# Copies, row splits and weight splits moved within the second half's routing rounds

## The edit

Copying a product into the stash becomes a step of its own, `keep`, with a place of its own in the list; the rule for which engine copies becomes `kept_by_act`. In the rounds, copies, weight splits and row transpositions get new places, and ahead of the rounds some steps change order, with fewer filler matmuls. Batch 14's `normed` becomes a step of the list: GpSimd takes one half and VectorE the other, where GpSimd took both. The first row fetch becomes a step too.

```diff
--- before.py
+++ after.py
@@ -62,55 +62,73 @@
 SINKHORN_AT = B - 5
 
 
+EARLY = 4
+
+
+def of_raw(at):
+    return at // M, at % M
+
+
 def window_steps():
 
-    yield from (("fc", 1, 13), ("values", 1, 15), ("sums", 0, 15), ("fc", 0, 14), ("x2T", 0, 13), ("warm", 4, 0),
-                ("x2", 1, 13), ("logits", 0, 13), ("fc", 1, 14), ("x2T", 1, 13), ("warm", 4, 0), ("x2", 0, 14),
-                ("logits", 1, 13), ("warm", 2, 0), ("x2T", 0, 14), ("turn", 0, 0), ("x2", 1, 14), ("logits", 0, 14),
-                ("warm", 9, 0), ("x2T", 1, 14), ("normed", 0, 15), ("turn", 0, 1), ("logits", 1, 14), ("fetch", 1, 0),
-                ("fc", 0, 15), ("fc", 1, 15), ("raw", 0, 0), ("w1", 1, 0), ("x2", 0, 15), ("raw", 0, 1), ("x2T", 0, 15),
-                ("w1", 1, 1), ("x2", 1, 15), ("raw", 0, 2), ("logits", 0, 15), ("x2T", 1, 15), ("raw", 0, 3),
-                ("logits", 1, 15), ("turn", 1, 0))
-    at = 4
-
-    def raw_step(at):
-        if M <= at + 6 < M * RAW:
-            yield "w1", (at + 6) // M, (at + 6) % M
-        if at % M in (3, 5) and at // M + 1 < RAW:
-            yield "turn", at // M + 1, at % M // 4
-            if at % M == 5 and at // M + 2 < RAW:
-                yield "fetch", at // M + 2, 0
-        yield "raw", at // M, at % M
-
+    yield from (("fc", 1, 13), ("values", 1, 15), ("sums", 0, 15), ("x2T", 0, 13), ("warm", 4, 0), ("logits", 0, 13),
+                ("normed", 0, 14), ("fc", 0, 14), ("x2", 1, 13), ("x2T", 1, 13), ("fc", 1, 14), ("fetch", 0, 0),
+                ("x2", 0, 14), ("logits", 1, 13), ("warm", 2, 0), ("x2T", 0, 14), ("x2", 1, 14), ("logits", 0, 14),
+                ("turn", 0, 0), ("warm", 6, 0), ("x2T", 1, 14), ("normed", 0, 15), ("turn", 0, 1), ("logits", 1, 14),
+                ("fetch", 1, 0), ("fc", 0, 15), ("fc", 1, 15), ("raw", 0, 0), ("x2", 0, 15), ("raw", 0, 1), ("x2", 1, 15),
+                ("keep", 0, 0), ("x2T", 0, 15), ("w1", 1, 0), ("raw", 0, 2), ("keep", 0, 1), ("logits", 0, 15),
+                ("x2T", 1, 15), ("w1", 1, 1), ("raw", 0, 3), ("logits", 1, 15), ("turn", 1, 0))
+    at = EARLY
     for n in range(SINKHORN):
         yield "shift", n, 0
-        yield from raw_step(at)
+        yield ("raw", *of_raw(at))
+        yield ("w1", *of_raw(at + 6))
         yield "sum", n, 0
-        yield from raw_step(at + 1)
-        yield "to_n", n, 0
+        if n == 0:
+            yield ("keep", *of_raw(at - 2))
+            yield ("keep", *of_raw(at - 1))
+        yield ("raw", *of_raw(at + 1))
+        yield ("keep", *of_raw(at))
         if n >= 2:
             yield "w0", 0, 2 * n - 4
-        yield from raw_step(at + 2)
+        yield "to_n", n, 0
+        yield ("keep", *of_raw(at + 1))
+        for k in range(3):
+            e, m = of_raw(at + k)
+            if m in (3, 5) and e + 1 < RAW:
+                yield "turn", e + 1, m // 4
+                if m == 5 and e + 2 < RAW:
+                    yield "fetch", e + 2, 0
+        yield ("raw", *of_raw(at + 2))
+        for k in range(1, 3):
+            if at + 6 + k < M * RAW:
+                yield ("w1", *of_raw(at + 6 + k))
         yield "norm", n, 0
         if n >= 2:
             yield "w0", 0, 2 * n - 3
+        yield ("keep", *of_raw(at + 2))
         if n < SINKHORN - 1:
             yield "to_e", n, 0
         at += 3
     yield "affinity", 0, 0
-    first = at
-    while at < M * RAW:
-        yield from raw_step(at)
-        at += 1
-        if (at - first) % 2 == 0 and (at - first) // 2 <= 4:
-            yield "activate", 0, (at - first) // 2 - 1
+    for n in range(M * RAW - at):
+        if at + n + 6 < M * RAW:
+            yield ("w1", *of_raw(at + n + 6))
+        yield ("raw", *of_raw(at + n))
+        yield ("keep", *of_raw(at + n))
+        if n in (1, 3, 5, 7):
+            yield "activate", 0, n // 2
     yield from (("slots", 1, 0), ("out", 0, 0), ("out", 0, 1), ("activate", 0, 4), ("out", 0, 2), ("activate", 0, 5),
                 ("out", 0, 3), ("activate", 0, 6), ("out", 0, 4), ("turn", RAW, 0), ("activate", 0, 7), ("out", 0, 5),
                 ("turn", RAW, 1), ("out", 0, 6), ("out", 0, 7))
 
 
-def late(e, m):
-    return M * e + m >= 4 + 3 * SINKHORN
+def kept_by_act(e, m):
+
+    at = M * e + m
+    if at < EARLY:
+        return at % 2 == 0
+    return at >= EARLY + 3 * SINKHORN or (at - EARLY) % 3 == 0
 
 
 def in_a(b, t):
@@ -549,6 +567,7 @@
 
             def fetch_rows(e):
                 if e == 0:
+                    pool.wait_ge(slots_kept[0], 1)
                     for t in range(T):
                         pool.wait_ge(x2_stored[t], 16 * HALF)
                 if e >= 2:
@@ -588,9 +607,6 @@
                     if i == B - 1:
                         for m in range(2):
                             split_w1_lo(2 * c + m)
-            normalise(B - 2)
-            pool.wait_ge(slots_kept[0], 1)
-            fetch_rows(0)
             for step, part, b in window_steps():
                 if step == "x2":
                     inv_std2(b, part)
@@ -802,7 +818,7 @@
                     take_values(b, part)
                 elif step == "turn":
                     round_rows(part, b)
-                elif step == "raw" and (b % 2 == 0 or late(part, b)):
+                elif step == "keep" and kept_by_act(part, b):
                     keep_raw(part, b)
                 elif step == "activate":
                     activate(b)
@@ -1359,8 +1375,9 @@
             def keep_raw(e, m):
                 if e == 0 and m == 1:
                     dve.wait_ge(x_bias_done, B)
+                    dve.wait_ge(xc_lo_done, B)
                 dve.wait_ge(raw_done, M * e + m + 1)
-                dve.tensor_copy(stash[e][:, m, :], hidden_ps[m % 2][:, :]).then_inc(raw_kept[1], 1)
+                dve.tensor_copy(stash[e][:, m, :], hidden_ps[m % 2][:, :]).then_inc(raw_kept[m % 2], 1)
 
             def number_rows():
                 dve.wait_ge(numbered, 1)
@@ -1434,7 +1451,7 @@
                                       ALU.mult).then_inc(normed, 1)
                 elif step == "turn":
                     split_rows(part, b)
-                elif step == "raw" and b % 2 == 1 and not late(part, b):
+                elif step == "keep" and not kept_by_act(part, b):
                     keep_raw(part, b)
                 elif step == "affinity":
                     for r in range(CAP // 8):
```

## The program it belongs to

```python
x = x + tanh(g_xattn) * xattn(ctx, ctx, layernorm(x))        # feature maps, softmax, fc_w, fc_b
# experts, on layernorm(x), each batch of 256 tokens by itself:
t = (x @ gate_query.T).T / exp(log_temp)                     # 16 experts x 256 tokens
for _ in range(6):                                           # the rounds
    t = t - logsumexp(t, axis=-2)                            # over experts
    t = t - logsumexp(t, axis=-1)                            # over tokens
gates, idx = top_k(exp(t), 64)                               # per expert
h = gelu(x[idx] @ w1[e] + b1[e])                             # 64 x 1024
out[idx] += gates * (h @ w2[e] + b2[e])
x = x + tanh(g_ffn) * out
```

## Baseline

| of the profiled execution | us |
|---|---|
| its own time | 1144.63 |
| span of the core | 1142.8 |
| TensorE (PE) busy | 1087.8 (95%) |
| ScalarE (ACT) busy | 711.6 (62%) |
| GpSimd (POOL) busy | 661.2 (58%) |
| VectorE (DVE) busy | 540.5 (47%) |

### Its profile

How to read it: one execution, slowest core, us unless ns; L and a number is a source line. 1 busy time by engine, 2 the same in 40 slices (tenths; PEclk the granted TensorE clock), 3 DMA queues, 4 the chain that set the end, 5 groups by cost and what they waited for, 6 DMA issues and landing times.

```text
span 1142.8 us, 24005 instructions
## 1 busy us (share of the span) xinstructions
PE 1087.8 (95%) x9238; PEld 944.8 (83%) x9238; DVE 540.5 (47%) x1045; ACT 711.6 (62%) x1306; POOL 661.2 (58%) x666
## 2 busy tenths in 40 slices
PE   8999999999987699998999999999999999999996
PEld 7777777777775578888899999999999999999996
DVE  5556566588744554554534333343334333343332
ACT  4565656666524567776676666666666666666654
POOL 3234443433454756775787667765777667765744
PEclk9999999999999999999999999999999999999999
DMA  3122222211353323444554434443444435443423
GB/s 92 32 80 77 80 81 80 77 48 63 95 149 92 111 74 88 99 98 86 107 102 94 102 84 92 100 94 88 94 87 106 94 86 94 94 100 85 83 33 38
DMA packets 110321, 98.94 MB, mean 87 GB/s; under 512 B 12800, under 2 KB 104064, under 8 KB 110208
## 3 DMA queue, kind: packets, MB, share of 16 engines
q1 hardware_dynamic: 85632, 63.82, 18.7%
q0 software_dynamic: 24576, 33.57, 17.7%
HBM read 71.92 MB, written 25.43 MB: 85 GB/s over the span
## 4 chain that ended last, share of the span: by engine, by line
PE 54%; issue 3%; DVE 2%; ACT 2%; POOL 1%; POOLq 0%; ACTq 0%
PE ex_hidden_ps L1733 24%; PE out_ps L1741 14%; PE first_bank L1741 13%; PE ex_xT_ps L1719 2%; DVE h_lo L1697 2%; POOL out_x L1612 1%; ACT h_hi L1661 0%; ACT hidden L1653 0%; ACT o_rows L1644 0%; ACT hidden L1656 0%; POOL w_lo L1593 0%; POOLq L1533 0%; ACT w_hi L1633 0%; DVE o_sum L1690 0%; ACT ex_x_hi L1637 0%
## 5 line engine op out<-in xcount | busy, mean ns | idle before, releaser
L1697 DVE TENSOR_TENSOR h_lo<-hidden,h_hi 128x512 fp32r<-128x512 f32 x248 | 211.8, 856 | 421.9 <-ACT h_hi L1661 421.8
L1653 ACT ACTIVATE hidden<-ex_hidden_ps,consts 128x512 f32<-128x512 f32 x224 | 154.1, 688 | 186.4 <-PE ex_hidden_ps L1733 177.7
L1593 POOL TENSOR_TENSOR w_lo<-w_in,w_hi 128x512 fp32r<-128x512 f32 x120 | 172.4, 1467 | 155.1 <-ACT w_hi L1633 154.6
L1612 POOL DMA_INDIRECT out_x<-o_rows,slot_row x128 | 207.4, 1620 | 52.3 <-issue 33.4
L1733 PE MATMUL ex_hidden_ps<-ex_x_hi,w_hi 128*128 128x512 f32 x448 | 181.1, 404 | 0.9 <-PEq L153 0.9
L1733 PE MATMUL ex_hidden_ps<-ex_x_lo,w_hi 128*128 128x512 f32 x448 | 177.5, 396 | 0.0
L1733 PE MATMUL ex_hidden_ps<-ex_x_hi,w_lo 128*128 128x512 f32 x448 | 175.5, 392 | 0.0
L1661 ACT ACTIVATE h_hi<-hidden 128x512 fp32r<-128x512 f32 x248 | 156.9, 633 | 22.8 <-ACT hidden L1656 0.4
L1741 PE MATMUL out_ps<-w_hi,h_hi 128*128 128x256 f32 x512 | 144.6, 283 | 5.9 <-DVE h_lo L1697 5.9
L1741 PE MATMUL out_ps<-w_hi,h_lo 128*128 128x256 f32 x512 | 144.7, 283 | 0.0
L1741 PE MATMUL out_ps<-w_lo,h_hi 128*128 128x256 f32 x512 | 144.6, 282 | 0.0
(11 more groups left out here) (216 smaller groups left out, 2276.9 us busy)
## 6 DMA issues: line engine op xcount, KB each, us to landing
w_in<-in_w SPq DMA_DIRECT2D x272, 128.0 KB, 2.2
recip_rows<-slot_index_scratch SPq DMA_DIRECT2D x64, 128.0 KB, 2.7
x_in<-in_x SPq DMA_DIRECT2D x16, 256.0 KB, 2.7
x_scratch<-x SPq DMA_DIRECT2D x32, 128.0 KB, 1.7
out_x<-x_out SPq DMA_DIRECT2D x16, 256.0 KB, 2.2
x_rows<-x_scratch,slot_row POOLq DMA_INDIRECT x128, 2.8
recip_rows<-in_w SPq DMA_DIRECT2D x16, 128.0 KB, 2.3
b<-in_b SPq DMA_DIRECT2D x16, 128.0 KB, 3.5
```

Of the source, the lines that this page charges most:

```text
L1593: pool.tensor_tensor(w_lo[e % 2][:, m, :], w_in[m % W_RING][:, :], w_hi[e % 2][:, m, :].bitcast(F32), ALU.subtract).then_inc(w_done, 1)
L1612: pool.indirect_dma_start(out=dram["out"], out_offset=bass.IndirectOffsetOnAxis(ap=slot_row[:, e, TS * h + t:TS * h + t + 1], axis=0), in_ ...
L1653: act.activation(hidden[q % 2][:, :], hidden_ps[f % 2][:, :], ACT.Gelu_apprx_tanh, bias=consts[:, e, m:m + 1]).then_inc(gelu_done, 1)
L1697: dve.tensor_tensor(h_lo[q % 4][:, :], hidden[q % 2][:, :], h_hi[q % 4][:, :].bitcast(F32), ALU.subtract).then_inc(h_done, 1)
```

## Timing with the edit

Run time stayed within half a per cent, down by 0.43%.

The changed kernel takes 1137.76 us (median of 21 runs, 1136.07 to 1141.53); the kernel before took 1142.02 us in 21 runs beside it. The ratio is 0.9957, 95% interval 0.9947 to 0.9968: 4.3 us in the difference of the medians.

What follows compares the result with a forecast made beforehand. No one engine was taken to bound the changed parts: TensorE waits on chains through other engines. Opening 5.5 plus rounds 4 minus first round 2.5 gave 7 us less, 1142.7 to about 1136 us, range 1131 to 1141.

Steps and rivals of the forecast that it cites:

- Time won ahead of it should stay won: After the rounds: TensorE's work keeps its order, so time won before it should last to the end; no size of its own.
- Opening, 5.5 us forecast: Ahead of the rounds: TensorE's waits for batches 14 and 15 shrink or go, together 5.5 us less.
- 2.5 at batch 14's first projection: Opening: normalising on two engines starts the projection about 1.2 us earlier, other steps hide most of its 2.9 us wait; 2.5 counted.
- 3.0 at the normalised rows of batch 15: Opening: the 3.0 us go, as batch 15's inverse deviations no longer stand behind the weight split GpSimd waited 4.48 us for.
- Rounds, 4 us forecast: Six rounds: delays such as a 0.69 us copy move behind the chain; over five rounds 4 of 12.0 us of waits go.
- row splits ahead of the norm: Rounds: named as counting against the gain, since splits of rows still stand ahead of the norm; no size given.
- First round, 2.5 us forecast as a cost: First round: copies of steps 2 and 3 come after the sum, TensorE's next two products and the transposition wait, about 2.5 us.
- The way to the slower side: All six rounds: later copies hold TensorE as in the first, 15 us lost against 9.5 won, about 1148 us; slower 0.07.

## Review

### Why the time fell inside the range, and for another reason

The forecast was 1136 us, 7 us less, all of it from the list of steps; measured were 1137.76 us and 4.3 us. The direction and the range held, the account of them did not: that the time lies in the range is in good part luck.

**The main cause** of the measured gain is a collision in the expert stage that the change did not touch and only happened to remove. In the kernel before, ScalarE starts one rounding (`h_hi`, at 520.21 us) 0.37 us behind its activation, elsewhere about 0.10. VectorE's subtraction of the low part, `h_lo`, then comes 0.27 us later than in the changed kernel, counted from the start of a scatter on GpSimd. It takes 4.18 us in place of 0.69 while GpSimd runs two weight splits; TensorE waits 3.0 us for `o_sum`, VectorE's next work, and its next 18 matmuls take 1.8 us more at a granted clock of 0.63. The gap belongs to a place in ScalarE's program: the change made that program three instructions shorter, and the gap fell on others. Two runs show it both ways. With the lists of the kernel before and six idle instructions added to ScalarE's program, the kernel took 1136.93 us against 1142.64 (ratio 0.9951, 0.9934 to 0.9969). With the changed lists and three such instructions, which puts the rounding back on the same place, gap and wait came back and the time was 1143.25 against the same 1142.64 us (ratio 1.0007, 0.9993 to 1.0020).

In all eight traces of this case the duration of that `h_lo` goes with its start: 4.18 us in the three where it starts about 0.5 us behind the scatter, 0.69 us in the five where it starts about 0.2 us behind it. On the collision itself, the Trainium skill, "SBUF — State Buffer", section "Who interferes with whom", says that a VectorE instruction with two inputs in SBUF contends with a GpSimd instruction that reads SBUF, that the shared port pair is an exclusive lock, and that the order of issue decides which of the two blocks. The traces agree that the two contend: `h_lo` has two such inputs, and when late it ended just behind the splits (525.06 and 524.50 us). GpSimd's spans are rough, so which of the two took the port first is not read from them.

**"Time won ahead of it should stay won", since TensorE's order after the rounds is kept:** this step failed. The stage behind the list, from the transposition of the slots on TensorE to the end, changed by 4.8 us (728.8 to 724.0 us), more than the list's own 2.1 us. The same order of work on TensorE does not mean the same times, when the length of another engine's program changes.

**Opening, 5.5 us forecast** (2.5 at batch 14's first projection, 3.0 at the normalised rows of batch 15, two waits together): 4.8 us were there at the first transposition of expert 1's rows, and the new opening with the old rounds still had 4.6 us at the slots. The size was near, but partly by terms that the forecast did not have. The waits it named did shrink: 2.9 us ahead of the projection became 1.0, and both waits for batch 15 are gone. But the projection does not start 1.2 us sooner (6.81 us behind the list's first one in both), and TensorE now waits 1.7 and 0.8 us for rows of batches 13 and 14. Its idle time fell by 1.8 us only; the other 3.0 us come from 14 fewer filler matmuls and a projection at the higher clock.

**Rounds, 4 us forecast:** with the old opening, and each copy of the steps ahead of the rounds right behind its product, the rounds had won 3.8 us by the sixth transposition to tokens. The step that failed is that this holds to the end: the sum had no term for the sixth round, although the prediction named row splits ahead of the norm. There both transpositions of expert 3's rows stand ahead of one norm, the second split starts 2.3 us behind the first, and the lead sank from 3.8 to 2.1 us. With one of them moved a round earlier, on top of earlier copies in the first round, the slots came 3.3 us sooner and the kernel took 1130.23 us in place of 1134.05 (medians of five runs, intervals overlapping).

**First round, 2.5 us forecast as a cost:** the term was undersized. TensorE waited 4.1 us for the copy of step 2, and the lead fell from 4.8 to 0.6 us. With the copies of steps 2 and 3 ahead of the round the slots came 4.3 us sooner, and the kernel took 1134.05 us (ratio to the kernel before 0.9919, 0.9900 to 0.9938, to be set against 0.9957). The way to the slower side, such a stall in all six rounds, did not come: the waits show it once.

**What stays open:** the list's 2.1 us in the trace do not show in the time once the collision is put back (1.0007). In that trace, and in that of the changed kernel, the list starts 1.6 to 1.7 us late, with a granted clock of 0.75 in 15 to 20 us, in code that all kernels share. The trace of the new opening with the old rounds has the same (1.5 us, 0.72); the two kernels with the new opening, the new rounds and the copies of steps 2 and 3 put early do not (within 0.1 us of before, 1.00). Nor is the lower clock only in the profiled executions: its mean over a run was 0.987 to 0.992 in the 12 runs with the collision put back, 0.990 to 0.994 in the 21 of the changed kernel, and 0.992 to 0.998 in the 18 of the kernel before beside the former. Whether that goes with these programs was not tried.

### What to carry to other kernels

Sum up a change in an instruction list station by station on the critical engine, and price each copy by who waits for it next: a copy moved behind a chain is free only until the product two steps on needs its buffer. When a total moves by half a per cent, compare the stages that were not touched first, and shift one engine's program by a few idle instructions before a gain is credited to the change. Two operations that each delay the same norm belong in different rounds.

### What the runs showed of the hardware that was not expected

ScalarE's gaps of 0.37 to 0.38 us ahead of an `h_hi`, elsewhere about 0.10, stand at instruction numbers that are multiples of 128 apart (822 in the kernel before; 1078, 1206, 1334 and 1974 in the changed one, counted in the built programs). It is not the work of that instruction: in the kernel before, the instructions 128 places ahead of 822 and 128 behind it are activations (`hidden`, at 466.00 and 579.81 us), and each starts 0.32 us behind the wait ahead of it, where 0.04 us is usual. Most such gaps are harmless; one of 0.27 us too much cost 4.8 us. What ScalarE does there no trace here shows.

The clock at the start differs between executions of the same code. The stretch of 15 to 20 us (length, busy time of each engine, granted clock, DMA share, GB/s) in the changed kernel, and then in the one with the early copies:

```profile
15.00:20.00 5.00, 4.92 (x36) 4.44 (x37) 2.43 (x4) 1.80 (x3) 0.21 (x1) 0.75 0.29 84
```

```profile
15.00:20.00 5.00, 4.94 (x52) 4.34 (x52) 2.41 (x4) 1.80 (x3) 0.19 (x1) 1.00 0.26 81
```

The 18 filler matmuls at 17.15 and 17.13 us took 3.90 us in the first and 2.27 us in the second. In 10 to 15 us the clock was 1.00 in both, and TensorE was busy for 2.59 and 2.76 of the 5 us; in the new opening with the old rounds it was busy for 2.92 us there, and the clock fell all the same, to 0.72 in 15 to 20 us.
